# Splitting W1 and D into column parts, with another order of groups, jobs and subtractions

**Profiler page.** One profiled execution on the slowest core, in us unless ns is written; L12 is line 12 of the kernel. 1 busy time (PEld: TensorE's weight loads), 2 busy tenths in 40 slices (PEclk: granted clock), 3 DMA queues, 4 the chain that ended last, 5 costly groups with the idle time before them and its releaser, 6 DMA issues.

```text
span 104.5 us, 1839 instructions
## 1 busy us (share of the span) xinstructions
PE 84.6 (81%) x607; PEld 55.0 (53%) x607; DVE 90.2 (86%) x183; ACT 73.3 (70%) x119; POOL 69.7 (67%) x96
## 2 busy tenths in 40 slices
PE   0019949979999794569999977999987999999960
PEld 0013724354375342456776655667665776868730
DVE  0599999999998799999999999999999999990221
ACT  5005799999961976548996979597989488854520
POOL 6046223572999248759999999999999999600000
PEclk9999999999999999855899999999999999999999
DMA  1998999910000000000000000000000000005022
GB/s 34 358 366 282 384 375 386 390 39 6 0 0 0 0 0 0 0 6 0 0 3 3 0 0 6 0 0 0 3 0 0 6 0 0 0 6 201 0 100 100
DMA packets 4857, 7.99 MB, mean 76 GB/s; under 512 B 366, under 2 KB 2415, under 8 KB 4848
## 3 DMA queue, kind: packets, MB, share of 16 engines
q1 hardware_dynamic: 4848, 7.87, 21.2%
HBM read 6.82 MB, written 1.05 MB: 75 GB/s over the span
## 4 chain that ended last, share of the span: by engine, by line
DVE 28%; issue 27%; PE 26%; DMA 7%; ACT 6%; SPq 4%; DVEq 0%
DVE sbank L405 11%; PE ebank L810 7%; PE abank L810 7%; DMA cs<-in_ctx 7%; DVE cs L431 2%; DVE amf L414 2%; DVE sbank L420 2%; DVE xs L360 2%; DVE stats L351 2%; PE fbank L749 2%; PE tbank L771 2%; ACT cl L587 2%; PE fbank L744 2%; PE tbank L772 2%; SPq L271 2%
## 5 line engine op out<-in xcount | busy, mean ns | idle before, releaser
L317 POOL TENSOR_SCALAR_AFFINE_SELECT diag<-amf 128x512 bf16<-128x512 f32 (+1 forms) x50 | 33.1, 685 | 9.2 <-DVE amf L414 9.2
L328 POOL TENSOR_TENSOR tt<-zz,big 128x512 f16<-128x512 f32 (+1 forms) x22 | 23.2, 1069 | 10.7 <-ACT big L616 10.7
L771 PE MATMUL tbank<-diag,tt 128*128 128x128 bf16 x166 | 23.2, 229 | 6.8 <-DVE tt L441 2.0
L771 PEld LDWEIGHTS tbank<-diag,tt 128*128 128x128 f16 x166 | 16.7, 103 | 13.9 <-issue 8.9
L772 PE MATMUL tbank<-diag,big 128*128 128x128 bf16 x166 | 23.1, 229 | 0.0
L616 ACT ACTIVATE big<-zz 128x1024 f16<-128x1024 f32 (+1 forms) x15 | 14.8, 990 | 11.5 <-DVE zz L431 11.5
L405 DVE TENSOR_REDUCE sbank<-w0s 128x8 f32<-128x1024 bf16 (+1 forms) x15 | 17.1, 1140 | 3.6 <-DMA w0s<-in_L_ffn_W 3.6
L772 PEld LDWEIGHTS tbank<-diag,big 128*128 128x128 f16 x166 | 17.1, 103 | 0.4 <-issue 0.3
L328 POOL TENSOR_TENSOR tt<-cs,big 128x512 f16<-128x512 f32 (+1 forms) x12 | 12.7, 1072 | 0.1
L616 ACT ACTIVATE big<-cs 128x1024 f16<-128x1024 f32 (+1 forms) x10 | 9.9, 993 | 3.7 <-DVE cs L431 3.6
L794 PE MATMUL fbank<-w0t,xt 128*128 128x512 f32 x32 | 11.0, 478 | 0.0
(11 more groups left out here) (103 smaller groups left out, 153.2 us busy)
## 6 DMA issues: line engine op xcount, KB each, us to landing
cs<-in_ctx SPq DMA_DIRECT2D x4, 512.0 KB, 7.4
w0s<-in_L_ffn_W SPq DMA_DIRECT2D x7, 256.0 KB, 8.1
w1s<-in_L_ffn_W SPq DMA_DIRECT2D x4, 448.0 KB, 9.1
xs<-in_x SPq DMA_DIRECT2D x2, 512.0 KB, 4.5
out<-xs SPq DMA_DIRECT2D x3, 256.0 KB, 2.6
out<-xs SPq DMA_DIRECT2D x2, 128.0 KB, 1.8
prow<-in_L_xattn_x_scale SPq DMA_DIRECT2D x2, 0.0 KB
prow<-in_L_xattn_x_zp SPq DMA_DIRECT2D x2, 0.0 KB
```

Of the source, the lines that this page charges most:

```text
L317: pool.affine_select(out=diag[:, u % DIAGS, 0:w, :], in_=src, compare_op=ALU.is_equal, fill=0.0, base=0, pattern=[[0, w], [-1, P]], channe ...
L328: pool.tensor_tensor(tt[:, g % BUFS, cols], ZZ[g % len(ZZ)][:, cols], big[:, g % BUFS, cols], ALU.subtract).then_inc(t_pool, 1)
L771: pe.matmul(dst, tt[:, q, cols], diag[:, u % DIAGS, c, :], start=True, stop=False)
```

**Starting point.**

| what | value |
|---|---|
| time, median of 3 runs | 106.38 us (105.99 to 106.51) |
| profiled execution, its own time | 106.21 us |
| its span, first to last instruction | 104.5 us |
| busy: PE, DVE, ACT, POOL | 84.6, 90.2, 73.3, 69.7 us |
| granted TensorE clock, mean | 0.967 |
| from 85 to 90 us, busy of 5: DVE, ACT, POOL | 5.00, 4.67, 5.00 us |
| from 90 to 95 us, busy of 5: DVE, ACT, POOL | 4.04, 2.87, 0.57 us |

**Computes.**

```python
# 512 tokens (B = 2, 256 each), H = 512, I = 1792
def _quant_dequant_fp8(x):            # per row, per chunk of 128 columns
    amax = max(abs(chunk)); scale = max(amax, 1e-4) / 448
    return float8_e4m3fn(chunk / scale) * scale
Xd  = _quant_dequant_fp8(layernorm(x))          # 512 x 512
W0d = _quant_dequant_fp8(W0)                    # 1792 x 512
W1d = _quant_dequant_fp8(W1)                    # 512 x 1792
D   = gelu(Xd @ W0d.T + bias0).astype(bf16)     # 512 x 1792
E   = _quant_dequant_fp8(D) @ W1d.T + bias1     # 512 x 512
x   = x + tanh(g_ffn) * E
```

**Change tried.** The groups of W1 and D are listed by column part: W1's first parts, the first parts of D tiles 0 and 1, W1's second parts, the second parts of the same two tiles, then D tiles 2 and 3. The second product of tiles 0 and 1 thus begins in the middle. The jobs stand two each at groups 6 and 7, then one a group up to group 19; jobs from the fifth on share three banks instead of four, since tile 1's second product holds the fourth. From group 7 to 21, VectorE takes the second unit of the even groups of 8 chunks and of all groups of 6; before, it took that of the groups of 8 from group 8 on. The last three groups are VectorE's alone, as before. Turns use four banks from group 22 on (before, from group 19), and there are six more filler matmuls, at groups 4 and 5.

```diff
-    w1 = [("w1", h, c, n) for h in range(HC) for c, n in parts]
-    dg = [("d", i, c, n) for i in range(TT) for c, n in parts]
-    groups = w0[:5] + xg + w0[5:] + w1 + dg
+    groups = w0[:5] + xg + w0[5:]
+    for c, n in parts:
+        groups += [("w1", h, c, n) for h in range(HC)] + [("d", i, c, n) for i in range(2)]
+    groups += [("d", i, c, n) for i in range(2, TT) for c, n in parts]
...
-    D0 = next(g for g in range(G) if groups[g][0] == "d")
+    D_END = [max(g for g in range(G) if groups[g][0:2] == ("d", i)) for i in range(TT)]
...
-    JOBS += [(i, c, w) for c, w in COLS for i in (2, 3)]
+    JOBS += [(i, c, w) for i in (2, 3) for c, w in COLS]
...
-    slots = list(range(XG[0] + 1, D0 + 1))
-    jobs_at = {g: [n for n in range(len(JOBS)) if n * len(slots) // len(JOBS) == g - slots[0]] for g in slots}
+    slots = [XG[1], XG[1], XG[1] + 1, XG[1] + 1] + list(range(XG[1] + 2, XG[1] + len(JOBS) - 2))
+    jobs_at = {g: [n for n in range(len(JOBS)) if slots[n] == g] for g in slots}
+    JOB_BANK = [n if n < 4 else (n - 4) % 3 for n in range(len(JOBS))]
+    job_before = [max((m for m in range(n) if JOB_BANK[m] == JOB_BANK[n]), default=None) for n in range(len(JOBS))]
...
-    ON_DVE = XG + [g for g in range(XG[1] + 2, LAST) if groups[g][3] == QW] + list(range(LAST, G))
+    ON_DVE = XG + [g for g in range(XG[1] + 2, LAST) if groups[g][3] < QW or g % 2 == 0] + list(range(LAST, G))
...
-    FILL = {2: 6, 3: 14, 4: 9}
+    FILL = {2: 6, 3: 14, 4: 12, 5: 3}
...
-    SECOND_AT = {D0 + 2 * i + 4: i for i in range(TT) if D0 + 2 * i + 4 <= G}
-    MORE_BANKS = first_unit[D0 + 2]
+    SECOND_AT = {D_END[i] + 3: i for i in range(TT) if D_END[i] + 3 <= G}
+    MORE_BANKS = first_unit[slots[-1] + 3]
...
                 else:
-                    pe.wait_ge(d_ready, n - 3)
+                    pe.wait_ge(d_ready, job_before[n] + 1)
...
                 if c0 == 0:
-                    pe.wait_ge(d_ready, len(JOBS))
+                    if i == 1:
+                        pe.wait_ge(d_ready, 4)
                     if i >= 2:
                         pe.wait_ge(e_ready, i - 1)
...
-                if g > D0:
+                if groups[g - 1][0] == "d":
                     second(g - 1)
```

More of the change, by code:

```diff
@@ L638, in gelu @@
                 act.wait_ge(f1_done, n + 1)
-                act.activation(dact[:, i, c * P:(c + w) * P], FBANKS[n % 4][:, 0:w * P], ACT.Gelu,
+                act.activation(dact[:, i, c * P:(c + w) * P], FBANKS[JOB_BANK[n]][:, 0:w * P], ACT.Gelu,
                                scale=INV).then_inc(d_ready, 1)
@@ L783, in bias @@
                 else:
-                    pe.wait_ge(d_ready, n - 3)
-                pe.matmul(FBANKS[n % 4][:, 0:w * P], scale_row[:, :], b0s[:, c0 * P:(c0 + w) * P], start=True, stop=False)
+                    pe.wait_ge(d_ready, job_before[n] + 1)
+                pe.matmul(FBANKS[JOB_BANK[n]][:, 0:w * P], scale_row[:, :], b0s[:, c0 * P:(c0 + w) * P], start=True, stop=False)
             def first(n):
@@ L791, in first @@
                 pe.wait_ge(op_ready, max(unit_at["x", i], unit_at["w0", c0 + w - 1]) + 1)
-                bank = FBANKS[n % 4][:, 0:w * P]
+                bank = FBANKS[JOB_BANK[n]][:, 0:w * P]
                 for c in range(HC):
```

**Forecast.** VectorE and GpSimd were taken to set the pace to about 87 us, then TensorE from 91.71 until ScalarE at 100.93; 106.4 - 0.7 - 0.8 + about 0.7 of unabsorbed stall gave 105.6 us, range 103.3 to 107.1.

**Effect.** New time over old: 1.0285, so slower.

The changed kernel takes 109.39 us (median of 4, 108.96 to 110.0) against 106.44 us: the ratio is 1.0285, with a 95% interval of 1.0224 to 1.0346. It is slower by 2.9%. The profiled execution took 108.96 us, with a span of 107.2 us, 2.7 us over that of before. Executions that took over 1.5% longer than the fastest of the same kernel are left out of every ratio here, on both sides.

A forecast was written before the change was run, and what follows sets the result against it.

The forecast's parts named there:

- other side: Strongest counter-case: TensorE late at steps 14 and 15 delays ScalarE's moves, whole gelu stall lands on VectorE; about 107.2 us; slower given 0.24.
- a stall of some 1.5 us, part of it absorbed: VectorE waiting for the last gelu, behind group 21's enlargement and group 19's move in ScalarE's order; about 0.7 us unabsorbed.
- VectorE's pace: VectorE's subtractions: loses 4 of 4 chunks, gains 6 of 2 chunks, some 0.8 us less; with the stall no gain, within 1 us.
- Tile 2's second product: Near the end: released by ScalarE's eviction of tile 0, about 4.0 us after group 23's division starts; 91.0 instead of 91.7, 0.7 us gained.
- The expected gain of the move: Second products of D tiles 0 and 1 go into earlier steps, so TensorE's backlog should be gone by group 22.
- Clock and filler: More filler matmuls raise the clock where TensorE isn't the limit: counted as nothing.

**Why the prediction was wrong.**

The prediction said 105.6 us (103.3 to 107.1), slightly faster; measured were 109.39 us, 2.9% slower. Its "other side", 107.2 us through a late TensorE and a gelu that is waited for, named the right mechanism with too small a size and too small a chance.

**Main cause.** The change puts the last of the 16 jobs of the first product at step 19 instead of 17, so that their gelus come only after VectorE wants their results, and it puts two parts of second products (2.4 us each) into steps that have a job already. VectorE, which had no idle time there before, now waits 4.97 us: 2.36 for an enlargement, 0.99 and 1.62 for gelus. Its divisions come late, ScalarE's enlargements of groups 21 and 22 behind them, and the moves of groups 19 and 20 behind those; TensorE, which has two turning banks until group 22, waits for these moves 1.11 and 1.59 us before the turns of groups 20 and 21. Group 20's turn is 2.05 us later than before; with the 1.59 us, less 0.9 us of work that no longer stands there, that is the 2.7 us by which the span grew.

With all jobs done by step 13 and nothing else changed, the three waits and the 1.59 us are gone (two waits of 0.88 and 0.71 us for earlier enlargements are new) and the kernel is back at the old time (ratio 1.003, interval 0.9974 to 1.0086, on the four of ten executions with a fully granted clock; 106.7 to 107.0 us against 109.0 and 109.4 of the changed kernel at full clock). With the two moved parts held back to the end, the 2.36 and 0.99 us waits are gone and only 1.66 us before group 24 is left. So the late jobs and the two crowded steps make the waits together. With the new job places put alone into the old kernel the ratio is 1.0238 too (interval 1.0106 to 1.0371), but by another way: TensorE, which has no break there from 79.88 us on, does two jobs in that stretch, 2.2 us together, and the 3.11 us that VectorE waits cost nothing more.

**The step that failed.** The prediction counted "a stall of some 1.5 us, part of it absorbed", and set it against VectorE's smaller work as no gain and no loss, 0.7 us in the sum. The wait of the last gelu alone was well sized: with the moved second products held back to the end, it measures 1.66 us. But the estimate took TensorE to be on time at that point. TensorE's two crowded steps make its turn of group 16 late; ScalarE, in its program order, waits for that turn (1.73 us) and for the job behind it (0.80 us) before it makes the enlargement that VectorE and GpSimd need, and the earlier gelu, which the prediction never looked at, is late as well. So the wait was 4.97 us where 1.5 stood, and where 0.7 us of unabsorbed stall stood in the sum, group 23's division is 3.07 us late and the end 2.7 us. The prediction also counted nothing for the turning banks, two until group 22 where there were four from group 19, although it is through them that the lateness reached TensorE.

**VectorE's pace.** Predicted: 0.8 us less work. Measured: group 23's division begins 3.07 us later with 4.97 us of waits, so 1.9 us less work, part of it (0.7 us) by the time that the waits begin. The sign was right and the size too small: the six new subtractions of 2 chunks took 2.7 us in all, 0.41 to 0.55 each, where half to two thirds of 1.1 us had been counted for each. It gained nothing: the old share of subtractions brings the same ratio (1.0294), because what VectorE saves it waits for.

**Tile 2's second product.** Predicted: it starts 4.0 us after group 23's division does, released by ScalarE's eviction of tile 0, against 4.7 us before, a gain of 0.7. Measured: 94.52 - 90.05 = 4.47 us, a gain of 0.3. The eviction wasn't last: ScalarE had it done at 93.89 (93.27 + 0.62), and TensorE was in group 22's turn until 94.52. The eviction's path was well sized (3.84 us against 4.0), but from 91.35 on TensorE itself is still the limit.

**The expected gain of the move.** Moving 4.8 us of TensorE's work forward was to remove its backlog. It did: with all jobs done by step 13, TensorE idles 2.60 us before group 20's turn. But the stretch from that turn to the last matmul only shrinks from 15.5 to 14.5 us, because tiles 2 and 3 and the second parts of tiles 0 and 1 are all behind it, and that turn starts later than before (87.00 against 85.44), since it now waits for a turning bank. The subtractions of group 20 were done there at 85.77, so about 1.2 us of the wait may be the bank's alone (an estimate from these rows). A kernel with four turning banks from an earlier group wasn't tried, so what two banks cost stays open.

**Clock and filler.** Right as far as they go: the profiled execution has a granted clock of 1.000 against 0.967 before, and it is slower all the same. The filler wasn't changed alone, so whether it raised the clock is not shown.

**What to carry over.**

When work is spread evenly over steps to fill an engine, look for the last consumer of the last piece: the engine that waits for it has no slack left to absorb it, and one step later can cost more than a step's evenness brings. Put a wait's size together with the lateness of every engine on its way: in-order queues pass a late TensorE through ScalarE to instructions that don't need TensorE at all. And a chain that names a busy engine (GpSimd, 39%) is a claim to be tested by changing that engine's load, not a verdict. And the same lateness can cost in one order what it doesn't in another: before a wait is called the cause, look whether the engine that ends last has a gap that comes from it.

**What the runs showed of the hardware.**

A subtraction on VectorE with both inputs in SBUF was not carried out beside one on GpSimd: one of the two had to wait. With all jobs done by step 13, GpSimd and VectorE:

```profile
78.79 1.16 POOL L330 TENSOR_TENSOR tt<-cs,big 128x512 f16<-128x512 f32 x1
```

```profile
78.94 1.30 DVE L443 TENSOR_TENSOR tt<-cs,big 128x256 f16<-128x256 f32 x1
```

VectorE's, of a form that takes 0.41 us elsewhere, starts 0.15 us after GpSimd's and ends at 80.24, 0.3 us after GpSimd's end at 79.95. In the changed kernel the two start within 0.01 us of each other, and it is GpSimd's that becomes longer, 1.45 us instead of 1.16, beside the 0.41 us at 77.25:

```profile
77.24 1.45 POOL L330 TENSOR_TENSOR tt<-cs,big 128x512 f16<-128x512 f32 x1
```

The Trainium skill, "SBUF — State Buffer", section "SBUF: two separate sides", calls this an exclusive lock that is held for a whole instruction; these rows agree.

With all jobs done by step 13 the mean granted clock was 1.000 in four of ten executions (106.7 to 107.0 us) and 0.938 to 0.976 in the other six (108.5 to 111.6 us); in the changed kernel it was 0.977 to 1.000. Why is not shown, since the profile is of an execution at full clock, and in that one TensorE's idle time of 2.60 us before 87.00 left the clock at 1.00. With the second products of tiles 0 and 1 spread as well, it fell to half (1.2 of 2.4 GHz) between 83.5 and 84.0 us, after TensorE had idled for 2.06 us and started again at 83.51, and was full again from about 90.5. So the length of one idle time doesn't tell which way it goes. That fall is in the stretch that ends the kernel, which took 1.8 us more; the kernel before has a fall of its own from about 44 to 50 us, where VectorE went on without a gap.
